# Three of layer one's four results as bfloat16 halves, turned and mixed in bfloat16

### What is the reference?

```python
# layer 0 (z: 1 x 256 x 256 x 64)
a = (z_norm @ W_ap + b_ap) * sigmoid(z_norm @ W_ag + b_ag) * m
b = (z_norm @ W_bp + b_bp) * sigmoid(z_norm @ W_bg + b_bg) * m
out = einsum('bikc,bkjc->bijc', a, b)      # contraction
x1 = z + (out @ W_z + b_z)                 # mixing, residual
# layer 1: layernorm of x1, projections and gates, contraction over rows,
# layernorm, product with out_w, gate, residual
```

### What was edited?

For the first three quadrants each fp32 value is turned in place into two bf16 halves. The upper 16 bits of its word already are a bf16 number; the difference of the value and that number is written as bf16 into the lower 16 bits. GpSimd does this for seven of the eight channel groups of a quadrant, one tick after a group's second unit, and VectorE for the last. `turn` then makes eight bf16 transposes (64 channels x 2 halves) in place of four fp32 ones, `turn_out` copies 1,024 bf16 in place of 512 fp32, and `mix` makes sixteen bf16 products of 64 columns (a high and a low part of W_z) in place of four fp32 ones of 128. W_z is split once near the start. The fourth quadrant stays as it was.

```diff
+        quad_parts = quad_0.bitcast(BF16).rearrange("p (j c a) -> p j c a", c=C, a=2)
...
+        def split_by_pool(n):
+            return n < GROUPS_C - 1
+
+        def split_group(engine, q, n, done):
+            cs = slice(CG * n, CG * (n + 1))
+            engine.tensor_tensor(quad_parts[:, :, cs, 0], quadrant(q)[:, :, cs], quad_parts[:, :, cs, 1],
+                                 ALU.subtract).then_inc(done, 1)
... GpSimd
+            def split(q, n):
+                pool.wait_ge(quad_done, after(GROUPS_C * q + n))
+                split_group(g, q, n, split_p)
...
+                past = unit_at(t - 1)
+                if past and past[0] < 3 and past[1] % 2 and split_by_pool(past[1] // 2):
+                    split(past[0], past[1] // 2)
                 for m in due("root", t):
... ScalarE
-                if m < P_BASE:
+                if in_parts(m):
+                    a.activation(overs_of(m), ps_ov, ACT.Copy).then_inc(turned_out, 1)
+                elif m < P_BASE:
... VectorE
+                past = unit_at(t - 1)
+                if past and past[0] < 3 and past[1] % 2 and not split_by_pool(past[1] // 2):
+                    split(past[0], past[1] // 2)
                     root_in_gap()
                 for h in halves[:-1]:
                     make(h)
... TensorE, turn
-                    pe.wait_ge(quad_done, after(GROUPS_C * (o // STEPS + 1) - 1))
-                    if o < 3 * STEPS:
-                        src = quadrant(0)[:, c0:c0 + COLS].rearrange("p (a b) c -> p a (b c)", b=2)
...
+                    if in_parts(m):
+                        q = o // STEPS
+                        pe.wait_ge(split_p, (GROUPS_C - 1) * (q + 1))
+                        pe.wait_ge(split_v, q + 1)
+                        for n in range(COLS):
+                            last = nc.tensor.transpose(ps_ov[:, n, :], quad_parts[:, c0 + n].rearrange(
+                                "p c a -> p (c a)"), ident_b[:, :])
... TensorE, mix
+                    if in_parts(m):
+                        for n in range(COLS):
+                            for part in range(2):
+                                last = mm(mixed_in(m)[:, n, :], overs_of(m)[:, n, :], w_z[:, part, :],
+                                          start=False, stop=part == 1, skip_group_check=True)
```

More of the change, by code:

```diff
@@ L399, in triangle_layers @@
         opair = sb("opair", [P, COLS // 2, P])
+        overs = opair[:, :, :].rearrange("p n k -> p (n k)").bitcast(BF16).rearrange("p (t k) -> p t k", k=P)
         stats = sb("stats", [P, 4, COLS, 3])
@@ L411, in triangle_layers @@
         w_gate = sb("w_gate", [P, 2, C], BF16)
-        w_out = [sb(f"w_out{n}", [P, P]) for n in range(2)]
+        w_out = sb("w_out", [P, P])
         w_pairs = sb("w_pairs", [P, P])
+        w_z = sb("w_z", [P, 2, C], BF16)
         bz_rows = sb("bz_rows", [P, C], BF16)
@@ L420, in triangle_layers @@
         ps_t = ctx.enter_context(nc.psum_tensor("ps_t", [P, COLS // 2, P], F32))
+        ps_ov = ps_t[:, :, :].rearrange("p n j -> p (n j)").bitcast(BF16).rearrange("p (t j) -> p t j", j=P)
         mask_table = ps_t[:, :, :].rearrange("p (kh op) j -> p kh op j", op=2)
@@ L462, in triangle_layers @@
         contracted, quad_done = sem("contracted"), sem("quad_done")
+        split_p, split_v = sem("split_p"), sem("split_v")
         turned, turned_out = sem("turned"), sem("turned_out")
@@ L533, in triangle_layers @@
         bz_rest = [temp(P, C) for _ in range(2)]
+        raw_z = temp(P, C)
         bz_part = [temp(P, C // 2).bitcast(BF16) for _ in range(3)]
@@ L539, in triangle_layers, with overs_of, in_parts @@
         opair_2 = masks[:, 0].rearrange("p h n -> p (h n)").rearrange("p (n k) -> p n k", k=P)
+        overs_2 = masks[:, 0].rearrange("p h n -> p (h n)").bitcast(BF16).rearrange("p (t k) -> p t k", k=P)
         def opair_of(m):
             return opair_2 if PAIRED <= m < P_BASE and m % 2 else opair[:, :, :]
+        def overs_of(m):
+            return overs_2 if PAIRED <= m and m % 2 else overs
+        def in_parts(m):
+            return m < X_BASE + 3 * STEPS
+        def split_by_pool(n):
[4 more added lines that the diff above has]
+                                 ALU.subtract).then_inc(done, 1)
         def pairs_of_buffers(m):
@@ L577, in triangle_layers @@
         act_loads.append((bz, row(b_z).broadcast_to([P, C])))
-        loads_diag = [(w_out[n][h * C:(h + 1) * C, h * C:(h + 1) * C], w)
-                      for n, w in enumerate((W_z, out_w)) for h in range(2)]
+        loads_diag = [(w_out[h * C:(h + 1) * C, h * C:(h + 1) * C], out_w) for h in range(2)]
+        loads_diag += [(raw_z[h:P:2, :], W_z) for h in range(2)]
         loads_diag += [(w_pairs[h:P:2, h * C:(h + 1) * C], W_z) for h in range(2)]
@@ L748, in _ @@
             g.memset(ident[:, :], 0.0).then_inc(idents, 1)
-            for w in (*w_out, w_pairs):
+            for w in (w_out, w_pairs):
                 last = g.memset(w[:, :], 0.0)
@@ L788, in prepare_bias, with prepare_z @@
                     link(last)
+            def prepare_z(n):
+                if n == 0:
+                    link(g.tensor_copy(w_z[:, 0, :], raw_z))
+                else:
+                    link(g.tensor_tensor(w_z[:, 1, :], raw_z, w_z[:, 0, :], ALU.subtract))
+            def split(q, n):
+                pool.wait_ge(quad_done, after(GROUPS_C * q + n))
+                split_group(g, q, n, split_p)
             def mask_operand(n):
@@ L855, in _ @@
                     prepare_bias(t - OTHERS_AT)
+                if OTHERS_AT + 5 <= t < OTHERS_AT + 7:
+                    prepare_z(t - OTHERS_AT - 5)
+                past = unit_at(t - 1)
+                if past and past[0] < 3 and past[1] % 2 and split_by_pool(past[1] // 2):
+                    split(past[0], past[1] // 2)
                 for m in due("root", t):
@@ L1059, in keep_other @@
                 if i == len(OTHER_SETS) - 1:
-                    dve.wait_ge(prep_p, 10)
+                    dve.wait_ge(prep_p, 12)
                 v.tensor_tensor(sets[n][0][:, 1, :], prep_ps[n][:, 0:w], sets[n][0][:, 0, :],
@@ L1117, in mask_unit, with split @@
                     [P, high_kh - low_kh, CG // 2, P]), ALU.mult).then_inc(masked_v, 1)
+            def split(q, n):
+                dve.wait_ge(quad_done, after(GROUPS_C * q + n))
+                split_group(v, q, n, split_v)
             def statistics(m):
@@ L1249, in _ @@
                     mask_unit(unit[0], unit[1] + 1)
+                    root_in_gap()
+                past = unit_at(t - 1)
+                if past and past[0] < 3 and past[1] % 2 and not split_by_pool(past[1] // 2):
+                    split(past[0], past[1] // 2)
                     root_in_gap()
@@ L1421, in turn @@
                 if m < P_BASE:
-                    pe.wait_ge(quad_done, after(GROUPS_C * (o // STEPS + 1) - 1))
-                    if o < 3 * STEPS:
-                        src = quadrant(0)[:, c0:c0 + COLS].rearrange("p (a b) c -> p a (b c)", b=2)
-                    else:
-                        src = quadrant(3)[:, :, :, c0 // 2:c0 // 2 + COLS // 2].rearrange("p c b n -> p n (c b)")
+                    if in_parts(m):
[5 more added lines that the diff above has]
+                                "p c a -> p (c a)"), ident_b[:, :])
+                        last.then_inc(turned, 1)
+                        return
+                    pe.wait_ge(quad_done, after(4 * GROUPS_C - 1))
+                    src = quadrant(3)[:, :, :, c0 // 2:c0 // 2 + COLS // 2].rearrange("p c b n -> p n (c b)")
                 else:
@@ L1439, in mix @@
                 if m < P_BASE:
-                    layer, w = 0, w_out[0] if o < 3 * STEPS else w_pairs
+                    layer, w = 0, w_pairs
                     if o == 0:
@@ L1453, in mix @@
                         pe.wait_ge(biased, o - 1)
+                    if in_parts(m):
[3 more added lines that the diff above has]
+                                          start=False, stop=part == 1, skip_group_check=True)
+                        last.then_inc(mixed, 1)
+                        return
                 else:
-                    layer, w = 1, w_out[1]
+                    layer, w = 1, w_out
                     pe.wait_ge(scaled, after(m - P_BASE - 1))
```

### What does the profiler show before the change?

How to read it: one execution, slowest core, us unless ns; L and a number is a source line. 1 busy time by engine, 2 the same in 40 slices (tenths; PEclk the granted TensorE clock), 3 DMA queues, 4 the chain that set the end, 5 groups by cost and what they waited for, 6 DMA issues and landing times.

```text
span 919.8 us, 25161 instructions
## 1 busy us (share of the span) xinstructions
PE 793.0 (86%) x9246; PEld 760.1 (83%) x9246; DVE 675.5 (73%) x1967; ACT 594.6 (65%) x816; POOL 597.2 (65%) x581
## 2 busy tenths in 40 slices
PE   3765667798989999799999998999899999999785
PEld 2654656798988998799988887988899989999775
DVE  5999998984998499845677876068834896067695
ACT  3998897476774477435777665377635775367675
POOL 6989996442885088706996665247742776189786
PEclk9999999999999999999999999999999999999999
DMA  4446665889994399678777797669852995966775
GB/s 129 114 120 201 199 202 177 286 301 379 301 325 134 98 277 319 204 233 310 219 211 236 210 297 285 252 179 281 277 183 84 277 299 160 344 215 218 228 258 192
DMA packets 154448, 211.89 MB, mean 230 GB/s; under 512 B 10712, under 2 KB 92888, under 8 KB 152280
## 3 DMA queue, kind: packets, MB, share of 16 engines
q1 hardware_dynamic: 153764, 210.21, 71.4%
q10 hardware_dynamic: 564, 0.08, 0.1%
HBM read 126.37 MB, written 83.89 MB: 229 GB/s over the span
## 4 chain that ended last, share of the span: by engine, by line
PE 38%; DVE 16%; DMA 14%; issue 13%; POOL 8%; ACT 6%; SPq 4%; DVEq 0%; POOLq 0%; ACTq 0%
PE bank L1409 20%; DVE stats L1142 6%; DMA xin<-in_x_dram 5%; PE ps_w L1458 4%; DMA xin<-x 4%; PE ps_t L1432 3%; PE bank L1388 3%; PE bank L1389 2%; POOL rstd L808 2%; POOL xin L840 2%; DMA xt<-xt 2%; POOL words L827 2%; DMA chunk<-xt 2%; DVE rhs L1093 1%; ACT xt L951 1%
## 5 line engine op out<-in xcount | busy, mean ns | idle before, releaser
L1409 PE MATMUL bank<-rhs,lhs 128*128 128x128 f32 x1536 | 226.9, 281 | 13.2 <-issue 4.8
L1409 PEld LDWEIGHTS bank<-rhs,lhs 128*128 128x128 f32 x1536 | 199.9, 196 | 14.8 <-issue 6.3
L808 POOL TENSOR_TENSOR rstd<-var,minus_half 128x8 f32<-128x8 f32 x112 | 198.6, 1773 | 8.8
L806 POOL TENSOR_TENSOR var<-stats,c_eps 128x8 f32<-128x8 f32 x112 | 29.4, 263 | 186.9 <-DVE stats L1142 186.9
L827 POOL TENSOR_TENSOR words<-xin,stats 128x504 f32<-128x504 f32 x128 | 134.3, 1050 | 10.9 <-PE ps_x L1469 6.2
L834 POOL TENSOR_TENSOR words<-words 128x504 bf16<-128x504 f32 x96 | 105.7, 1101 | 53.9 <-DVE words L1228 53.0
L915 ACT ACTIVATE sig<-bank 128x512 f32<-128x512 f32 x192 | 112.8, 609 | 29.7 <-PE bank L1389 28.4
L1142 DVE BATCH_NORM_STATS2 stats<-xin 128x6 f32<-128x128 f32 x512 | 123.1, 286 | 7.7 <-DMA xin<-in_x_dram 7.5
L951 ACT ACTIVATE xt<-ps_x 128x1024 bf16<-128x1024 bf16 x96 | 98.5, 1026 | 44.1 <-PE ps_x L1469 37.2
L840 POOL TENSOR_TENSOR xin<-xin,words 128x512 f32<-128x512 f32 x64 | 88.6, 1384 | 44.5 <-DMA xin<-x 38.7
L1469 PE MATMUL ps_x<-ident_b,words 128*128 128x128 bf16 x1024 | 80.9, 223 | 33.7 <-POOL words L834 31.3
(11 more groups left out here) (161 smaller groups left out, 2114.8 us busy)
## 6 DMA issues: line engine op xcount, KB each, us to landing
chunk<-xt SPq DMA_DIRECT2D x80, 512.0 KB, 4.7
xin<-in_x_dram SPq DMA_DIRECT2D x128, 256.0 KB, 3.8
xt<-xt SPq DMA_DIRECT2D x64, 512.0 KB, 5.5
x<-xin SPq DMA_DIRECT2D x64, 256.0 KB, 4.3
xin<-x SPq DMA_DIRECT2D x64, 256.0 KB, 4.9
out_dram<-xin SPq DMA_DIRECT2D x64, 256.0 KB, 4.5
spill<-lhs SPq DMA_DIRECT2D x8, 1024.0 KB, 5.9
chunk<-xcol SPq DMA_DIRECT2D x16, 512.0 KB, 5.6
```

The source lines that it names most:

```text
L808: g.tensor_tensor(rstd[:, m % 2], var[:, m % 2], minus_half[:, :], ALU.pow).then_inc(rooted, 1)
L1409: last = mm(bank[:, n], operand_of(q // 4, "lhs", kh)[:, c, :], operand["rhs"][:, kh, c, :], start=kh == 0, stop=kh == HALVES - 1)
```

### What were the times without the change?

| what | value |
|---|---|
| time, median of 3 runs | 918.33 us (914.41 to 922.89) |
| span of the profiled execution | 919.8 us |
| TensorE busy | 793.0 us (86%) |
| VectorE busy | 675.5 us (73%) |
| ScalarE busy | 594.6 us (65%) |
| GpSimd busy | 597.2 us (65%) |
| DMA | 211.89 MB, mean 230 GB/s |
| ScalarE copy of 128 x 1024 bf16 from PSUM (L951) | 1026 ns |
| ScalarE sigmoid of 128 x 512 f32 from PSUM (L915) | 609 ns |
| VectorE product of 128 x 504 f32 (L1228) | 736 ns |

### Did it help?

Change in run time: +0.37%.

The changed kernel takes 922.4 us (median of 20 runs, 916.73 to 926.73) against 918.51 us before (20 runs): ratio 1.0037, 95% interval 1.0019 to 1.0055. It is slower by 0.37%, about 3.4 us (the medians differ by 3.9), clear of noise and well within 1%.

A forecast was written before the change was run, and what follows sets the result against it. VectorE and the DMA queues were taken to hold the pace in the first two phases, GpSimd beside a full TensorE in the third; 918.3 - 4 + 8.5 = 922.8 us, predicted as 922 us, range 911 to 934.

The forecast's parts named there:

- the path by GpSimd's queue: At each contraction's start GpSimd works off the last steps; that chain runs through VectorE's normalising and masks to TensorE, already stalling 1.30 us.
- The mixing gets 0.43 us cheaper a step: On TensorE, mixing falls from 0.89 to 0.46 us, turning stays about 0.45; 21 us over 48 steps leaves TensorE.
- Little of it reaches the end: Of TensorE's saving, 2 of 14 us kept in the first two phases and 2 of 7 us in the third.
- The splits cost 2.5 us in each of the second and third contraction: GpSimd's splits there, the first ahead of the last step's root, take 2.1 to 4.3 us each; 2.5 us per contraction.
- The forecast's strongest rival: Splits at 4 us beside masks hold GpSimd's queue, 5 us a seam, about 934 us; slower by over 1% given 0.29.
- The first contraction pays 1.5 us: GpSimd's splits in the first contraction cost 1.5 us, part of 6.5 us for the three contractions.
- The last split on VectorE: At each phase's start, the last group's split of about 1.4 us delays the start by some 0.7 us: 2 us.
- ScalarE's copy of twice the elements: ScalarE's copy of the turned block grows from 0.6 to 1.03 us, about eating what the earlier mixing gives it.
- 8.5 us of cost and 4 of gain: Cost: 6.5 us for splits in contractions plus 2 us at phase starts; gain: 2 us in phases one and two, 2 in three.

### Why the time came out as forecast, and what the forecast had wrong

The main cause of the measured slowdown: GpSimd makes its splits (fp32 values turned into two bfloat16 halves) while a contraction runs, and there they hold up the work that TensorE waits for. From the first to the last evacuation (ScalarE's copies out of PSUM) the second contraction takes 34.67 us in place of 28.80, the third 34.59 in place of 31.72. With the splits of these two quadrants moved to VectorE, behind its masks (the products that make TensorE's operands ready), they took 28.88 and 30.79 us, and the kernel went from 0.37% slower than before to 0.38% faster (0.9962, interval 0.9941 to 0.9982).

In the changed kernel's trace the hold-up goes by GpSimd's queue. The first split stands ahead of the inverse root of the last normalising step, VectorE's normalising and masks wait for that root, and TensorE's next unit (16 instructions) comes 2.92 us late in the second contraction and 2.76 in the third. In the second, the granted clock then was 0.50 for 6.8 us, and the loss grew to 5.87 us, though TensorE no longer waited for anything.

The forecast was 922 us (its sum gives 922.8) and the measurement 922.4. The size of the whole was right, and so was the path by GpSimd's queue; TensorE's clock was put at nothing, and several terms were off and cancelled.

1. *The mixing gets 0.43 us cheaper a step, the turning does not change.* Held: sixteen products in 0.47 us instead of 0.89, transposes 0.45.

2. *Little of it reaches the end: about 2 us in the first two phases and 2 in the third.* Right that most is lost, but not settled in size. In the third phase GpSimd was busy 22.53 of 23 us both before and after, so it holds the pace, as forecast: late in that phase evacuations came 7.42 us apart, against 7.23 before. In the changed kernel the phases won 5.7 us in sum. With the splits alone and fp32 mixing they won 3.8, so that much cannot be the mixing's: time lost at a seam is partly won back in the phase behind it (I take it that loads and other engines run ahead meanwhile; this was not isolated). With the mixing alone and no splits the phases won nothing, and the kernel's 0.9969 has an interval that holds 1. With the splits on VectorE, where the contractions lost nothing in sum, they won 4.2. By whole times, bfloat16 mixing was worth 0.7% between the two kernels with GpSimd's splits, 927.7 and 922.4 us, but on the changed stretch of their traces 1.7 us. What the mixing alone is worth stays open.

3. *The splits cost 2.5 us in each of the second and third contraction, since the first one stands ahead of the last step's root in GpSimd's queue.* The path held, and nearly the size: the root started 2.4 us later and took 0.5 us longer, and TensorE's unit came 2.92 and 2.76 us late. What the step lacked is the clock: in the second contraction 2.95 us more went at the lower clock. In the third the clock was low before the change too, and the whole loss was 2.87 us.

It also took the GpSimd operation's length beside a mask, and never asked what the split does to the mask. A mask of 1.21 us took up to 2.91, a normalising of 0.68 us took 2.36, and eleven masks in a row took 20.18 us in place of 13.39. In the changed kernel those eleven masks kept ahead of a TensorE that was late and at the lower clock. But with the first two splits moved behind the last steps' work, so that none stood ahead of a root, the two contractions still took 33.70 and 33.69 us at a clock of 1.00: behind the third evacuation, where TensorE now waited for masks, the second contraction took 20.17 us in place of 17.00 before. So the collision costs by itself where a late root no longer hides it, and the later place in the queue was worth about 1 us each. Against a kernel without splits the two contractions of the changed kernel pay 5.8 and 5.7 us, against the kernel before 5.9 and 2.9.

The forecast's strongest rival, 4 us a split and 5 us at each of two or three seams for 934 us, did not come: the splits took 1.89 to 2.88 us, and only the second contraction lost over 5 us, half of it at the lower clock.

4. *The first contraction pays 1.5 us.* It paid 0.8. There the masks' table lies in PSUM, and all sixteen masks took 0.668 to 0.686 us, splits or not. The Trainium skill's page "SBUF — State Buffer", section "Who interferes with whom", has the rule: "A DVE instruction with two SBUF inputs contends with a GpSimd instruction that reads SBUF" (DVE is VectorE). By the same page of the Trainium skill, section "SBUF: two separate sides", whichever of the two starts first gets the shared port pair for its whole instruction. The trace agrees: in the first contraction the mask, with one input in PSUM, keeps its 0.68 us beside running splits, and the low-part subtraction right after it, with both inputs in SBUF, takes 2.45 us in place of 0.73; it started just after the second of the two splits shown first, of 1.90 us.

```profile
201.87 3.81 POOL L562 TENSOR_TENSOR quad<-quad 128x1024 bf16<-128x1024 f32 x2
203.24 0.68 DVE L1153 TENSOR_TENSOR lhs<-lhs,ps_t 128x512 f32<-128x512 f32 x1
203.84 2.45 DVE L1280 TENSOR_TENSOR words<-words 128x504 bf16<-128x504 f32 x1
```

5. *The last split on VectorE, 1.4 us, delays each phase's start by 0.7 us, 2 us in all.* Held: the split took 1.37 to 1.47 us, the starts came 0.46, 0.55 and 0.98 us later, 2.0 us in sum.

6. *ScalarE's copy of twice the elements eats what the earlier mixing gives it.* The copy took 1.02 us in place of 0.60, as forecast. It is no cause of the loss: with the splits alone and the short copy the kernel took 927.7 us, 1.08% more than before, and with the long copy and no splits 916.9.

In sum the forecast had 8.5 us of cost and 4 of gain; on the changed stretch of the trace they were 11.5 and 5.7. Both terms were short, so the balance came out near the measured one. That the time was met so closely is luck: the cost lacked the clock, and part of the gain is not the mixing's.

### What carries over to other kernels?

Before work goes to an idle GpSimd, look at what stands behind it in GpSimd's own queue, and at what VectorE does at the same moment: here, where both read two SBUF operands, each paid for the other, and the price falls on whoever waits for VectorE. Moving such work can trade the one loss for the other. An engine's idle stretch has to be found in time, not in its busy share: VectorE looked the fuller engine, but was idle behind its masks and could do the splits there for nothing but the last one. A cost that is won back in the next stage and a gain that shows only when something else is late do not add up; measure each alone.

### What did the runs show of the hardware?

The same split took 1.89 us on GpSimd and 1.32 to 1.48 us on VectorE when neither was disturbed. A split and a mask side by side took up to 2.88 and 2.91 us in the changed kernel, against 1.89 and 1.21 alone; a mask with one input in PSUM kept its 0.67 to 0.69 us.

In the second contraction of the changed kernel, after a stretch of 8 us in which TensorE was busy for 3.9 us, the granted clock fell from 1.00 to 0.54 (parts of it at 0.50, the lower of its two levels, 1.2 in place of 2.4 GHz), and a unit of 16 fp32 instructions took 3.78 us in place of 2.05. That the waiting brought the clock down is not shown. In the kernel with GpSimd's splits held until the masks were over, TensorE waited 1.78 and 1.31 us in the second contraction and the clock stayed at 1.00; in the third it waited 0.68 and 1.31 us, and the clock was 0.80 between the second and third evacuation.
